# Chunked linear attention with a routed feed-forward block: 128x128 turns in the chunk loops, and the feed-forward attention's products with v a step later

**Profiler page.** How to read it: one execution, slowest core, us unless ns; L and a number is a source line. 1 busy time by engine, 2 the same in 40 slices (tenths; PEclk the granted TensorE clock), 3 DMA queues, 4 the chain that set the end, 5 groups by cost and what they waited for, 6 DMA issues and landing times.

```text
span 2080.7 us, 67128 instructions; the slowest of 8 cores (2051.1 to 2080.7 us)
## 1 busy us (share of the span) xinstructions
PE 1564.0 (75%) x26720; PEld 895.3 (43%) x26720; DVE 1048.8 (50%) x1877; ACT 920.2 (44%) x1893; POOL 408.8 (20%) x414
## 2 busy tenths in 40 slices
PE   1287867678897784776886777886888888989883
PEld 1144534445555452333433333332455555555551
DVE  4666746466676654333111333211566666667652
ACT  3345545456555551333321343322355555555551
POOL 0022212422222421232011232011111111111110
PEclk9999989899999997867998877998999999999996
DMA  9644594344334343601876401877334322333223
GB/s 209 174 93 77 103 85 92 78 107 84 45 64 89 69 124 124 220 2 41 257 216 218 175 15 41 262 218 191 99 109 132 119 96 99 119 114 119 89 84 102
DMA packets 189391, 247.23 MB, mean 119 GB/s; under 512 B 97440, under 2 KB 121504, under 8 KB 188960
## 3 DMA queue, kind: packets, MB, share of 16 engines
q1 hardware_dynamic: 106432, 166.68, 26.8%
q0 software_dynamic: 82656, 76.26, 18.4%
HBM read 207.55 MB, written 86.52 MB: 141 GB/s over the span
## 4 chain that ended last, share of the span: by engine, by line
PE 56%; issue 15%; DMA 13%; ACT 7%; DVE 6%; POOL 1%; another core or an unknown queue 0%; DVEq 0%; SPq 0%; ACTq 0%; POOLq 0%
PE pbW L1226 17%; PE pbW L1243 12%; DMA g_dram<-AR 6%; PE pbW L1274 5%; PE pbW L1354 5%; PE pbW L1464 4%; ACT AR L678 4%; DMA AR<-x 4%; PE pbW L1234 3%; PE pbW L1550 2%; PE pbW L1555 1%; DVE AR L1159 1%; PE pbW L1503 1%; DVE AR L1023 1%; PE pbW L1321 1%
## 5 line engine op out<-in xcount | busy, mean ns | idle before, releaser
L678 ACT ACTIVATE AR<-pbW 128x512 bf16<-128x512 f32 (+1 forms) x1097 | 603.7, 608 | 614.4 <-PE pbW L1234 268.0
L1226 PE MATMUL pbW<-AR 64*64 64x64 bf16 (+1 forms) x17888 | 476.4, 204 | 162.9 <-issue 97.0
L1226 PEld LDWEIGHTS pbW<-AR 64*64 64x64 bf16 x17888 | 397.5, 112 | 337.4 <-issue 335.2
L1023 DVE TENSOR_TENSOR AR<-pbW,AR 128x512 bf16<-128x512 f32 x372 | 256.6, 690 | 362.2 <-ACT AR L678 226.7
L1243 PE MATMUL pbW<-AR 128*64 128x512 bf16 x2048 | 298.4, 414 | 23.2 <-issue 21.0
L545 POOL TENSOR_TENSOR AR<-AR,na_sb 128x512 bf16<-128x512 bf16 x62 | 64.4, 1039 | 820.6 <-DVE AR L1003 560.3
L1243 PEld LDWEIGHTS pbW<-AR 128*64 128x64 bf16 x2048 | 104.3, 115 | 102.2 <-issue 44.4
L1274 PE MATMUL pbW<-AR 128*128 128x512 bf16 x512 | 125.9, 395 | 24.5 <-DVE AR L1003 22.8
L1354 PE MATMUL pbW<-AR 128*128 128x512 bf16 x512 | 127.6, 394 | 7.2 <-ACT AR L678 3.3
L560 POOL TENSOR_TENSOR AR<-AR,frec_sb 128x256 bf16<-128x256 bf16 (+1 forms) x64 | 80.2, 1252 | 226.1 <-DVE frec_sb L1152 226.1
L1234 PE MATMUL pbW<-id_bf,AR 64*64 64x64 bf16 x3040 | 87.3, 198 | 44.7 <-POOL AR L555 26.3
(11 more groups left out here) (116 smaller groups left out, 1735.0 us busy)
## 6 DMA issues: line engine op xcount, KB each, us to landing
AR<-x SPq DMA_DIRECT2D x64, 512.0 KB, 5.0
AR<-w12b_dram SPq DMA_DIRECT2D x44, 512.0 KB, 6.4
AR<-x POOLq DMA_DIRECT2D x32, 512.0 KB, 5.4
g_dram<-AR POOLq DMA_DIRECT2D x32, 512.0 KB, 6.0
AR<-g_dram SPq DMA_DIRECT2D x32, 512.0 KB, 5.9
y<-AR SPq DMA_DIRECT2D x32, 512.0 KB, 3.2
AR<-wqkvb_dram SPq DMA_DIRECT2D x12, 1024.0 KB, 10.4
w12b_dram<-w POOLq DMA_DIRECT2D x22, 512.0 KB
```

What stands on the lines that cost most here:

```text
L678: ac_done(e.activation(out, in_, AF.Copy), *label)
L1023: dv_done(e.tensor_tensor(after, NU_B[:, :, 1, :], before, ALU.add), "U", r, n, li)
L1226: inst = e.matmul(out[half(i), hp], lhsT[half(i), hp, :], rhs[half(i), hp], start=first and hp in starts, stop=True, skip_group_check=True ...
```

**Starting point.**

| what | value |
|---|---|
| time, median of 3 | 2089.66 us (2079.43 to 2106.73) |
| profiled execution: its time, its span | 2082.22 us, 2080.7 us |
| busy over the span: PE, DVE, ACT, POOL | 75%, 50%, 44%, 20% |
| 1226: products of the chunks, 64x64 | x17888, 476.4 us busy |
| 1234: turns of the chunks, 64x64 | x3040, 87.3 us busy, 44.7 us idle before |
| 560: scaling by GpSimd in the feed-forward attention | x64, 80.2 us busy |
| PE busy in 1500 to 1550 us (second chunk loop) | 43.53 of 50 us, granted clock 0.97 |
| PE busy in 900 to 950 us (feed-forward attention) | 35.05 of 50 us, granted clock 0.74 |

**Reference program.**

```python
# recurrent layer, k normalised per head, per chunk of 64 tokens
attn = softmax(where(mask, -inf, qi @ ki.T * scale))
chunk_out = attn @ vi + 0.1 * (qi @ M)
for each token t of the chunk:            # in the kernel: an inverse by six levels of doubling
    M = M - alpha * (M k_t) k_t' + beta * v_t k_t'
s = concat(chunk_out) @ Wo.T

# feed-forward layer on the CAP = 512 tokens picked of each sequence
q, k, v = rmsnorm(x_sel, g1) @ W_qkv.T
att = softmax(where(mask, -inf, q @ k.T / 8))
x_attn = (att @ v) @ W_out.T
h2 = rmsnorm(x_sel + x_attn, g2)
x_proc = x_sel + x_attn + silu(h2 @ W1.T) * (h2 @ W2.T) @ W3.T
```

**Patch.** Three turns per chunk become four matmuls of 128x128 each (`turns`) in place of 16. Such a turn of two neighbouring pairs swaps parity in the pair and partition half, so what is turned lies with its head pair's parity `b` in the partition half. Products of a turned tile with a turned or other laid-out tile (`gram`: k with k; `recall`: state with q) go from row half `b` to column half `i`, in two calls of eight matmuls, the second of which waits for the first; other work stands between them. The output's product with the attention weights comes first (ahead of `forget`), the product with the state after it. The weights of k and v, the rows of wo and the constants alpha and beta are laid out to match; wo is loaded by four transfers. In the feed-forward attention the product with v comes a step later than the turn, and VectorE scales the rows, by two operations with a scalar per partition, right after the reciprocal, in place of one of GpSimd.

```diff
--- before.py
+++ after.py
@@ -554,12 +554,6 @@
                 e.wait_ge(*of("attnT mm", r, n - 1))
             po_done(e.tensor_tensor(attn_sb[:], sm_sb[:], over(srec_sb[:]), ALU.mult), "attn", r, n)
 
-        def scale_E(e, r, j):
-            w = 128 * (j % 4 + 1)
-            e.wait_ge(*of("f rec", r, j))
-            po_done(e.tensor_tensor(E_sb[j % 4][:, :, 0:w], E_sb[j % 4][:, :, 0:w],
-                                    frec_sb[j % 4][:].unsqueeze(2).to_broadcast([128, 2, w]), ALU.mult), "E", r, j)
-
         def cast_weights(e, piece):
 
             if piece < 8:
@@ -629,12 +623,19 @@
                 sig.up(name, e.dma_start(out=w[:], in_=d.rearrange("(k p) o -> p k o", p=128)), 16)
                 sig.mark((name,), name)
 
+            def load_wo():
+                for i in range(2):
+                    for b in range(2):
+                        sig.up("wo", e.dma_start(out=wo_sb[half(i), b::2, :],
+                                                 in_=woT_d.rearrange("(m i b c) o -> i b c m o", m=4, i=2, b=2)[i, b]), 16)
+                sig.mark(("wo",), "wo")
+
             load_weights("wk", wk_sb, wqkvT3_d[1])
             load_weights("wv", wv_sb, wqkvT3_d[2])
             load_weights("wq", wq_sb, wqkvT3_d[0])
             pieces = 9 + KFF + DFFP // 256
             scale_kv(e, 0, 0)
-            load_weights("wo", wo_sb, woT_d)
+            load_wo()
             for n in range(NCH):
                 if n + 2 < NCH:
                     scale_kv(e, 0, n + 1)
@@ -655,8 +656,6 @@
                     gather_rows(e, 1, last_x)
             barrier(e, "gpsimd", "feed forward")
             for r in range(R):
-                for j in range(NF):
-                    scale_E(e, r, j)
                 gate_rows(e, r)
                 scatter_gate(e, r, last_x)
             barrier(e, "gpsimd", "second")
@@ -816,7 +815,7 @@
 
             for a in range(2):
                 copy_qk(0, a)
-            for j in range(NF + 3):
+            for j in range(NF + 4):
                 if j < NF:
                     w = 128 * (j % 4 + 1)
                     e.wait_ge(*of("f max", r, j))
@@ -830,8 +829,8 @@
                                 "f exp", r, j)
                     if j % 4 < 2 and j // 4 + 1 < NP:
                         copy_qk(j // 4 + 1, j % 4)
-                if j >= 3 and (j - 3) % 4 == 3:
-                    hp = (j - 3) // 4
+                if j >= 4 and (j - 4) % 4 == 3:
+                    hp = (j - 4) // 4
                     ac_copy(e, ("oT", r, hp), oT_sb[:, hp, :], pb[1], ("oT mm", r, hp))
             for qb in range(NCAP):
                 e.wait_ge(*of("z", r, qb, 1))
@@ -1146,10 +1145,13 @@
                                             pbW[1 + j % 2][:].rearrange("p (i c) -> p i c", i=2)[:, :, 0:w],
                                             axis=AX.X, op=ALU.max, negate=True), "f max", r, j)
                 if 1 <= j <= NF:
+                    w, fr = 128 * ((j - 1) % 4 + 1), frec_sb[(j - 1) % 4]
                     e.wait_ge(*of("f exp", r, j - 1))
-                    if j >= 5:
-                        e.wait_ge(*of("E", r, j - 5))
-                    dv_done(e.reciprocal(frec_sb[(j - 1) % 4][:], fsum_sb[(j - 1) % 4][:]), "f rec", r, j - 1)
+                    dv_done(e.reciprocal(fr[:], fsum_sb[(j - 1) % 4][:]), "f rec", r, j - 1)
+                    e.wait_ge(*of("f rec", r, j - 1))
+                    for i in range(2):
+                        E = E_sb[(j - 1) % 4][:, i, 0:w]
+                        dv_done(e.tensor_scalar(E, E, fr[:, i:i + 1], None, ALU.mult), "E", r, j - 1)
                 if j >= 3:
                     jj = j - 3
                     kb = jj % 4 + 1
@@ -1228,12 +1230,23 @@
                                     tile_position=(64 * i, 64 * i))
             return inst
 
-        def transposes(e, out, in_):
-            for hp in range(NP):
+        def products_across(e, out, lhsT, rhs, b, first):
+
+
+
+            for hp in range(b, NP, 2):
                 for i in range(2):
-                    inst = e.matmul(out[half(i), hp, :], in_[half(i), hp, :], id_bf[half(i), half(i)],
-                                    start=hp == 0, stop=True, skip_group_check=True,
-                                    tile_position=(64 * i, 64 * i))
+                    c = 2 * (hp // 2) + i
+                    inst = e.matmul(out[half(i), hp], lhsT[half(b), c, :], rhs[half(b), c],
+                                    start=first, stop=True, skip_group_check=True,
+                                    tile_position=(64 * b, 64 * i))
+            return inst
+
+        def turns(e, out, in_):
+
+            for m in range(NP // 2):
+                inst = e.matmul(out[:, 2 * m:2 * m + 2, :], in_[:, 2 * m:2 * m + 2, :], id_bf[:],
+                                start=m == 0, stop=True, skip_group_check=True)
             return inst
 
         def by_token(e, bank, n, w, part):
@@ -1278,11 +1291,14 @@
             e.wait_ge(*of("kn", r, n))
             if n >= 2:
                 e.wait_ge(*of("Mn", r, n - 1))
-            pe_done(transposes(e, blk(GB), kn_sb[n % 2]), "kT mm", r, n)
-
-        def gram(e, r, n):
-            e.wait_ge(*of("kT", r, n))
-            pe_done(products(e, blk(GB), kT_sb[n % 2], kT_sb[n % 2], True), "G mm", r, n)
+            pe_done(turns(e, blk(GB), kn_sb[n % 2]), "kT mm", r, n)
+
+        def gram(e, r, n, b):
+            if b:
+                e.wait_ge(*of("G half", r, n))
+            else:
+                e.wait_ge(*of("kT", r, n))
+            pe_done(products_across(e, blk(GB), kT_sb[n % 2], kT_sb[n % 2], b, True), "G mm" if b else "G half", r, n)
 
         def level(e, r, n, li):
             tile = NUL_sb[n % 2][li % 2]
@@ -1312,7 +1328,7 @@
         def state_transposed(e, r, n):
             e.wait_ge(*of("Mt", r, n))
             e.wait_ge(*of("W", r, n - 1))
-            pe_done(transposes(e, blk(GB), Mt_sb), "Mn mm", r, n)
+            pe_done(turns(e, blk(GB), Mt_sb), "Mn mm", r, n)
 
         def scores(e, r, n):
             if n:
@@ -1326,7 +1342,7 @@
             e.wait_ge(*of("attn", r, n))
             if r == 0 and n in SPREAD:
                 e.wait_ge(*of("sbcast", 1, SPREAD.index(n)))
-            pe_done(transposes(e, blk(AB), attn_sb), "attnT mm", r, n)
+            pe_done(turns(e, blk(AB), attn_sb), "attnT mm", r, n)
 
         def forget(e, r, n):
             e.wait_ge(*of("U", r, n, LV - 1))
@@ -1336,11 +1352,18 @@
         def outputs(e, r, n):
             if n >= 2:
                 e.wait_ge(*of("s", r, (n - 2) // 2, n % 2))
-            if n:
+            e.wait_ge(*of("attnT", r, n))
+            pe_done(products(e, blk(VB), v_sb[n % 2], attnT_sb, True), "out part" if n else "out mm", r, n)
+
+        def recall(e, r, n, b):
+
+            if b:
+                e.wait_ge(*of("out half", r, n))
+            else:
                 e.wait_ge(*of("Mn", r, n))
-                products(e, blk(VB), Mn_sb, qT_sb[(n // WIN) % 2][:, :, toks(n % WIN)], True)
-            e.wait_ge(*of("attnT", r, n))
-            pe_done(products(e, blk(VB), v_sb[n % 2], attnT_sb, n == 0), "out mm", r, n)
+                e.wait_ge(*of("out part", r, n))
+            pe_done(products_across(e, blk(VB), Mn_sb, qT_sb[(n // WIN) % 2][:, :, toks(n % WIN)], b, False),
+                    "out mm" if b else "out half", r, n)
 
         def project_out(e, r, m, nn):
             n = 2 * m + 2 + nn
@@ -1381,7 +1404,8 @@
             for hp in range(NP):
                 qproj(e, r, 0, hp)
             k_transposed(e, r, 0)
-            gram(e, r, 0)
+            for b in range(2):
+                gram(e, r, 0, b)
 
         def pe_chunk(e, r, n):
 
@@ -1390,10 +1414,14 @@
             if ahead:
                 level(e, r, n, 0)
             if n:
+                outputs(e, r, n - 1)
                 forget(e, r, n - 1)
-                outputs(e, r, n - 1)
+            if n >= 2:
+                recall(e, r, n - 1, 0)
             if ahead:
                 kproj(e, r, n + 1, 0)
+            if n >= 2:
+                recall(e, r, n - 1, 1)
             if ahead:
                 level(e, r, n, 1)
             if ahead:
@@ -1417,9 +1445,11 @@
             if r == 0 and n in SPREAD:
                 spread(e, 1, SPREAD.index(n), AB)
             if n + 2 < NCH:
-                gram(e, r, n + 1)
+                gram(e, r, n + 1, 0)
             if n // WIN + 1 < NCH // WIN:
                 qproj(e, r, n // WIN + 1, n % WIN)
+            if n + 2 < NCH:
+                gram(e, r, n + 1, 1)
             if ahead:
                 level(e, r, n, 5)
             if n >= 2:
@@ -1428,6 +1458,8 @@
 
         def pe_chunks_end(e, r):
             outputs(e, r, NCH - 1)
+            for b in range(2):
+                recall(e, r, NCH - 1, b)
             for nn in range(2):
                 project_out(e, r, NT - 1, nn)
 
@@ -1519,14 +1551,15 @@
             f_v(e, r)
             for a in range(2):
```

(15 more changed lines are left out.)

**Estimate beforehand.** TensorE was taken to bind the second chunk loop and to wait for VectorE's copy in the attention. 2089.7 us less 20 (chunk loops) and 51 (attention) gave about 2019 us, 1982 to 2056 eight times in ten.

**Outcome.** New time over old: 0.9514, so faster.

The changed kernel takes 1982.39 us (median; 1979.54 to 2039.71) where the kernel before, measured beside it, takes 2086.76 us. The ratio is 0.9514, with an interval of 0.9465 to 0.9563. The profiled execution took 1980.58 us, its longest span is 1979.0 us. In the execution of 2039.71 us four cores had a lower granted clock (0.82 to 0.83, where the others had 0.92 to 0.93), and it is not in the ratio.

A forecast was written before the change was run, and what follows sets the result against it.

The forecast's parts named there:

- the wait that goes: Feed-forward attention: TensorE's wait for VectorE's copy of the turned block, 1.36 us a step, goes with products a step later.
- waits that come up: Feed-forward attention: waits for exponentials and row maxima then appear and give back about 0.55 us of the 1.36 a step.
- the clock: Feed-forward attention: fewer gaps should lift TensorE's granted clock from 0.74; no time of its own was given.
- VectorE has room, GpSimd did not bind: Feed-forward attention: GpSimd's scaling held nothing long; on VectorE it costs 0.5 us a step, VectorE staying below 2.5 us.
- the chunk part's mechanism: Second chunk loop: 12 turns at 80 ns cost 0.96 us, not 1.44; 0.5 us saved, 0.4 kept a chunk.
- The first loop: First chunk loop: TensorE has gaps and other engines share the chain, so a gain of 0.25 us a chunk.
- The strongest way to slower: Chunks stall for ScalarE copies and half products, 1.2 us more over 64; attention gains nothing: about 2137 us; slower 0.04.

**Why the prediction was right, and for which reasons it was not.**

**The main cause.** The kernel became 104 us faster, in two places. The two feed-forward attention stages fell from 122.5 to 83 and 84 us, since the product with v no longer stands right behind the turn whose copy it needs: with that step alone they took 80.0 and 81.8 us. Half of the fall is idle time of TensorE, the other half is its granted clock, which rose from 0.74 to 0.93. The second chunk loop fell from 646.3 to 616.1 us (from 638 to 646 us in three kernels with the old chunk code, to 616 and 619 in two with the new), since TensorE's queue has 8% fewer instructions and its fetches come late half as often; with the bulk loads and stores of the last step, behind which those fetches wait, taken away from both kernels, the loop takes 579.1 us in the kernel before and 581.6 us in the changed one, so without those transfers the chunk part gains nothing there.

**The range held by luck.** 2019 us was forecast, with 1982 to 2056, and 1982.39 measured: inside by 0.39 us, where executions of the changed kernel took 1979.54, 1980.58 and 1984.21 us. That it would be faster by over 2% was right with room. 71 us of gain were expected and 104 came. By stages, which sum to 115, 78 us came in the attention where 51 were expected, 30 in the second loop where 13 were, 7 in the first where 8 were.

**Right: the wait that goes.** The prediction took 1.36 us a step that TensorE waited for VectorE's copy, and gave back 0.55 us to waits that come up. The 1.36 was misread: it divides 31.2 us by 23 steps, while the 138 products in those rows, five a step in the mean, are 27.6 steps and give 1.13 us; over the whole stage it is 38.0 us in 32 waits, 1.19 us each. The trace of the stage has 39.4 us of idle time before and 18.3 after, 0.66 us less in each of 32 steps, where 0.81 was expected. By the idle time alone the attention would have gained about 42 us and not 51. The waits that came up are for ScalarE: 6.5 us for its copy of a finished head pair, 2.8 us for the exponentials, which were named, and none for row maxima.

**Mis-sized: the clock.** The prediction said that fewer gaps should lift the granted clock and put no time on it. It is nearly half of the attention's gain: the same 560 matmuls take 83.3 us of TensorE's time before, at a granted clock of 0.74, and 64.6 after, at 0.93. The clock has two levels, 1.2 and 2.4 GHz, and a mean of 0.74 is about half of the time at the lower one. The same eight matmuls of 512 columns, a head pair's projection, took 3.44 us in one place of that stage and 1.90 us in another. TensorE had stood still for 0.7 to 2.3 us in each step before, and no longer does. The gap removed and the clock regained were 21 and 19 us per stage.

**Right: VectorE has room, GpSimd did not bind.** The prediction held that GpSimd's scaling held up little and that VectorE could take it over. VectorE is busy for 58.35 us of the 32 steps, 1.8 us a step, under the 2.5 that were allowed. With GpSimd still scaling, the stages are 2 to 3 us shorter than with VectorE's two operations. That part of the change, 15.7 us more of VectorE's time in a stage, is a small loss.

**Wrong: the chunk part's mechanism.** The prediction let 12 turns of 128x128 cost 0.96 us a chunk and save 0.5, from turns that had 75 ns each in another stage. In the chunks the same kind of row gives 97 ns where nothing disturbs, 1.17 us for a chunk, and 0.16 us less than 48 small ones at 27.7 ns; and since such rows overlap their neighbours, the chunk gets only 0.06 us of it, by the time from each matmul's start to the next one's. (For the same reason the 378 us of 400 that TensorE was said to be busy in the second loop are 348.5.) And a cost was left out: products that read one row half and write both column halves take 26.4 ns from start to start, against 19.2 ns for those on the two diagonal quarters, 0.23 us a chunk more. An undisturbed chunk became longer, from 16.3 to 16.7 us. These products also come in calls of eight in place of sixteen; how much of the price is the tile and how much the shorter call was not tested.

**What the chunk part gained by.** A stop called "issue", inside a product where the program has no wait, at a multiple of 256 instructions of TensorE's queue: before, 25 to 29 of the 99 blocks of 256 in the second loop came late by over 0.6 us, 40 to 51 us in all; after, 11 to 14 of 91, with 12 to 18 us. Over chunks 3 to 24 the mean chunk went from 18.47 to 17.37 us, which is 1.1 us less: late blocks gave 1.0 (1.56 to 0.54 us a chunk on the cores where they can be counted), the loss at half clock 0.5 (0.66 to 0.13), and the longer undisturbed chunk took some 0.4 back. The half clock follows the stops: in a loop with almost no late blocks, both kernels ran at a granted clock of 1.00 nearly throughout. With 72 idle register moves a chunk put in the changed kernel's queue, the late blocks' time went back from between 12 and 18 to between 26 and 43 us, though those moves also cost some 0.45 us a chunk by themselves.

Why half of the late blocks disappear for 8% of the instructions can be estimated from the traces. With 36 matmuls and as many weight loads less in a chunk, a block of 256 instructions lasts longer, 6.05 us in the mean where it was 5.40, while the packet for the next block lands as long after the block's start as before (3.65 us, 3.74 before), and TensorE can go on 1.4 us after the landing. If the landings of the kernel before are set against its own block lengths in every combination, 30% of the blocks are late (27% were); against the block lengths of the changed kernel, 19%; the changed kernel's own landings give 16% (14% were). So the longer block would be some three quarters of the fall. No run changes the length of a block alone, and this stays an estimate.

**The first loop.** It gained 7 us in the median core where 8 were forecast, and by other terms, which is luck. On cores 0 to 3, which end last in the changed kernel, it became longer (689 to 701 us before, 703 to 717 after). Its late blocks fell likewise, from about 71 to about 50 us on the cores that can be counted. But one stop grew: where the transposing loads of a window meet the weight casts, one block came 19.0 us late in the changed kernel (L1248 are its turns).

```profile
270.26 0.29 PE L1248 MATMUL pbW<-id_bf,AR 128*128 128x128 bf16 x2
289.55 0.37 PE L1248 MATMUL pbW<-id_bf,AR 128*128 128x128 bf16 x2 [19.00 <-issue]
```

```profile
q1 hardware_dynamic: 1856, 0.45, 86.9%
q0 software_dynamic: 1628, 1.03, 71.0%
q8 instruction: 1, 0.02, 1.3%
```

The second fence is the DMA view of that stop: small packets fill the engines, and the one instruction packet begins 12 us after the block ended and takes 4.0 us. That chunk takes 35 us in the median core after, 25 before, and accounts for 10 us that the loop would else have gained. It depends on where the block ends in the queue: in the changed kernel, and with the chunk part alone, all six cores whose blocks can be counted stop there for 13 to 19 us, at the same instruction; of four kernels with the old chunk code, three have a stop of 19 to 22 us on one of six cores, a chunk earlier, and the kernel before has none over 8.7 us. No run changed those transfers, so this is a reading of the traces and not shown by an experiment.

**The strongest way to slower did not come.** In it every chunk waited for both ScalarE copies and for the split products, 1.2 us a chunk in all, and VectorE held the attention back. The waits of the 64x64 products for ScalarE rose only from 13.6 to 17.3 us in 28 chunks, 0.13 us a chunk, and the split products waited for one another 0.8 us in all.

**What to carry to other kernels.**

Where a product stands right behind the step whose copy it needs, count with the wait twice: once as idle time, and once as the clock that TensorE loses by it on all the work between. Idle time named "issue" in the midst of a product with no wait was here a late fetch of instructions; where an engine has tens of thousands of instructions and bulk transfers run beside it, fewer instructions can be worth more than the array's time says. And price a changed array tile from each matmul's start to the next one's, in the place where it will stand: the quarter-tile products that write across the diagonal, in calls of eight, took 26.4 ns against 19.2 ns on it in calls of sixteen, and busy times of single groups, which overlap, made the difference look twice as large.

**What the runs showed of the hardware.**

- TensorE's instructions come in blocks of 256 by DMA packets of 16384 bytes, which mostly take 0.9 to 1.3 us. At 97% DMA load none moved in 5.0 us; TensorE stood for 2.63 us. In the late blocks of all these kernels TensorE went on 0.9 to 1.7 us (median 1.4) after a packet had landed.
- Turning 128x128 by a matmul took 80 ns in the chunks from its start to the next matmul's, and four turns of 64x64 took 4 x 21.2 = 85 ns: hardly more, for four times the instructions.
- A register move between matmuls of 512 columns is not hidden: 72 of them cost some 0.45 us a chunk, 6 to 7 ns each.
